# A graph attention layer: the residual added by VectorE from PSUM, and statistics over two interleaved rows

**Profiler page.** How to read it: one execution, slowest core, us unless ns; L and a number is a source line. 1 busy time by engine, 2 the same in 40 slices (tenths; PEclk the granted TensorE clock), 3 DMA queues, 4 the chain that set the end, 5 groups by cost and what they waited for, 6 DMA issues and landing times.

```text
span 742.5 us, 22145 instructions
## 1 busy us (share of the span) xinstructions
PE 659.2 (89%) x5575; PEld 584.2 (79%) x5575; DVE 598.1 (81%) x2578; ACT 580.8 (78%) x1676; POOL 493.4 (66%) x521
## 2 busy tenths in 40 slices
PE   1026988999999989999989999989999999999986
PEld 1015977988987878888978898877988988888854
DVE  3134667989988978999988989778999999989793
ACT  0015987998888978999969999877999999889632
POOL 3577777777777777777777777765777777772000
PEclk9999997999998998999999999989999999999998
DMA  1445777587776877777767778757777887786233
GB/s 32 67 115 136 175 166 170 121 187 184 179 184 159 186 181 163 177 177 180 177 160 181 179 184 188 183 134 163 190 184 181 185 192 183 175 187 163 71 89 77
DMA packets 211713, 118.14 MB, mean 159 GB/s; under 512 B 86619, under 2 KB 203388, under 8 KB 211568
## 3 DMA queue, kind: packets, MB, share of 16 engines
q1 hardware_dynamic: 194672, 82.96, 45.7%
q0 software_dynamic: 16896, 33.58, 21.4%
HBM read 89.68 MB, written 26.76 MB: 157 GB/s over the span
## 4 chain that ended last, share of the span: by engine, by line
PE 48%; SPq 19%; DMA 11%; issue 8%; DVE 8%; ACT 3%; POOL 2%; ACTq 0%; DVEq 0%; POOLq 0%
PE p_out L1214 10%; PE p_out L1217 9%; PE p_h L1234 9%; SPq L649 7%; PE p_att L1257 6%; PE p_src L1265 4%; DMA xs<-in_x_dram,idx 4%; PE p_att L1252 3%; SPq L646 3%; PE p_node L1270 3%; DMA xn<-in_x_dram 2%; SPq L636 2%; PE p_h L1240 2%; SPq L708 2%; SPq L655 2%
## 5 line engine op out<-in xcount | busy, mean ns | idle before, releaser
L748 POOL DMA_INDIRECT xs<-in_x_dram,idx x500 | 477.7, 955 | 163.8 <-issue 144.7
L1126 ACT ACTIVATE rs<-xs,negmean 128x128 f32<-128x128 f32 x500 | 160.7, 401 | 109.2 <-DVE negmean L879 104.0
L1217 PEld LDWEIGHTS p_out<-v,mask 128*100 128x100 f32 x944 | 121.5, 172 | 65.0 <-issue 64.4
L865 DVE BATCH_NORM_STATS2 moments<-xs 128x6 f32<-128x128 f32 x500 | 133.6, 282 | 43.6 <-DMA xs<-in_x_dram,idx 32.5
L1130 ACT ACTIVATE rn<-xn,negmean 100x128 f32<-100x128 f32 x500 | 158.9, 396 | 0.0
L1234 PE MATMUL p_h<-w_h,rsT 128*128 128x132 f32 x1000 | 143.6, 290 | 9.6 <-ACT efT L1163 9.6
L869 DVE BATCH_NORM_STATS2 moments<-xn 100x6 f32<-100x128 f32 x500 | 121.5, 277 | 35.0 <-DMA xn<-in_x_dram 34.5
L1234 PEld LDWEIGHTS p_h<-w_h,rsT 128*128 128x128 f32 x1000 | 130.9, 202 | 10.2 <-issue 10.2
L1214 PE MATMUL p_out<-xn,ident 100*100 100x512 f32 x236 | 132.0, 642 | 4.7 <-ACT o L1149 4.6
L1217 PE MATMUL p_out<-v,mask 128*100 128x128 f32 x944 | 127.3, 279 | 0.0
L1257 PE MATMUL p_att<-w_tgt,rnT 128*100 128x4 f32 x1000 | 108.3, 231 | 0.0
(11 more groups left out here) (122 smaller groups left out, 756.7 us busy)
## 6 DMA issues: line engine op xcount, KB each, us to landing
xn<-in_x_dram SPq DMA_DIRECT2D x125, 200.0 KB
out_dram<-o SPq DMA_DIRECT2D x125, 200.0 KB
ef<-in_edge_attr_dram SPq DMA_DIRECT2D x500, 32.0 KB
rel_row<-relative_node_scratch SPq DMA_DIRECT2D x125, 100.0 KB
xs<-in_x_dram,idx POOLq DMA_INDIRECT x500
same_as_before_scratch<-hs SPq DMA_DIRECT2D x4, 252.0 KB
flags<-same_as_before_scratch SPq DMA_DIRECT2D x25, 40.3 KB
hs<-in_dst_dram SPq DMA_DIRECT2D x1, 195.3 KB
```

Source lines behind the costliest of these rows:

```text
L748: gp.indirect_dma_start(out=xs[:, s.at % GB, i, :], out_offset=None, in_=x, in_offset=bass.IndirectOffsetOnAxis(ap=idx[:, b, u:u + 1], axis=0)
L865: nc.vector.bn_stats(flat[:, u, 0, :], xs[:, s.at % GB, i, :]).then_inc(stats_raw, 1)
L1126: last = nc.scalar.activation(rs[:, s.at % SHORT, i, :], xs[:, s.at % GB, i, :], ACT.Relu, scale=2.0, bias=negmean2[:, s.at % SHORT, i, 0:1])
L1217: last = nc.tensor.matmul(sums_bank[0:NT, i, :], mask[:, s.at % SHORT, i, :], v[:, s.at % SHORT, i, :], start=False, stop=i == GU - 1)
```

**Timings so far.**

- median of 3 runs: 736.92 us (736.57 to 741.36)
- the profiled execution: 744.2 us, span 742.5 us, mean granted clock of TensorE 0.964
- busy: TensorE (matmul): 659.2 us, 89%
- busy: VectorE: 598.1 us, 81%
- busy: ScalarE: 580.8 us, 78%
- busy: GpSimd: 493.4 us, 66%
- chain that ended last: PE 48%, DMA queue of SyncE 19%, DMA 11%, issue 8%, DVE 8%

**Reference program.**

```python
h = relu(layernorm(x))
hn = (h @ W_node.T).reshape(N, 4, 32); e = (edge_attr @ W_edge.T).reshape(E, 4, 32)
att = sum(concat([hn[src], hn[dst], e], -1) * a, -1)
att = where(att > 0, att, 0.2 * att)
m = maximum(segment_max(att, dst), 0.0)
ex = exp(att - m[dst])
denom = segment_sum(ex, dst) + (E - deg)[:, None] * exp(-m)
out = x + segment_sum((ex / denom[dst])[:, :, None] * hn[src], dst)
```

**Change tried.**

`sums` no longer multiplies the node rows by the identity; its four matmuls each start their own part of the bank. ScalarE's copy of the bank is gone: a new function `outputs` of VectorE adds the bank and the node rows, at the beginning of a step. The load that overwrites the node rows now waits for that add and not for the sums. `bn_stats`, which keeps count, mean and sum of squares of the even and of the odd elements apart, took one row at a time, and the two halves were then combined; now it takes two rows interleaved, so that the halves are the two rows. There are four such instructions a step in place of eight, and the combining falls away: from `means`, from `variances` (two instructions a batch in place of six), and the factor 2 from the relu. The new names `negmean`, `var`, `root` stand for `negmean2`, `var4`, `r4`.

```diff
-        moments = sb("moments", [P, BR, BU, 2, 2, 3])
+        moments = sb("moments", [P, BR, BU // 2, 2, 2, 3])
...
             def load_nodes(s):
                 b, us = place(s)
-                wait(sp, sums_done, s.value(1, 1 - LONG))
+                wait(sp, out_ready, s.value(1, 1 - LONG))
...
             def statistics(s, small_part):
...
-                flat = moments[:, b, :, :, :, :].rearrange("p u a c m -> p u a (c m)")
-                for i, u in enumerate(range(us.start, us.stop)):
-                    nc.vector.bn_stats(flat[:, u, 0, :], xs[:, s.at % GB, i, :]).then_inc(stats_raw, 1)
+                flat = moments[:, b, :, :, :, :].rearrange("p q a u m -> p q a (u m)")
+                for i in range(0, GU, 2):
+                    u = us.start + i
+                    nc.vector.bn_stats(flat[:, u // 2, 0, :],
+                                       xs[:, s.at % GB, i:i + 2, :].rearrange("p u d -> p d u")).then_inc(stats_raw, 1)
                     small_part(i)
+                    small_part(i + 1)
                 dve.wait_ge(node_loaded[s.at % LONG], s.turns(LONG, 16, 16))
-                for i, u in enumerate(range(us.start, us.stop)):
-                    nc.vector.bn_stats(flat[0:NT, u, 1, :], xn[:, b, u, :]).then_inc(stats_raw, 1)
+                for i in range(0, GU, 2):
+                    u = us.start + i
+                    nc.vector.bn_stats(flat[0:NT, u // 2, 1, :],
+                                       xn[:, b, u:u + 2, :].rearrange("n u d -> n d u")).then_inc(stats_raw, 1)
                     small_part(GU + i)
+                    small_part(GU + i + 1)
...
-                nc.vector.scalar_tensor_tensor(negmean2[:, s.at % SHORT, :, :], half[:, :, :, 0, 1], -1.0, half[:, :, :, 1, 1],
-                                               ALU.mult, ALU.subtract).then_inc(means_ready, 1)
+                nc.vector.tensor_scalar(negmean[:, s.at % SHORT, :, :, :], pairs, -1.0, None, ALU.mult).then_inc(means_ready, 1)
...
+            def outputs(s):
+                b, us = place(s)
+                dve.wait_ge(sums_done, s.value(1, 1))
+                wait(dve, out_stored[s.at % GB], s.turns(GB, 16))
+                nc.vector.tensor_tensor(o[:, s.at % GB, :, :], bank_of_sums(s)[0][0:NT, :, :], xn[:, b, us, :],
+                                        ALU.add).then_inc(out_ready, 1)
...
             def variances(s, n):
...
-                    nc.vector.tensor_tensor(r4[:, :, :], half[:, :, :, 0, 1], half[:, :, :, 1, 1], ALU.subtract).then_inc(rstd_steps, 1)
-                    nc.vector.tensor_tensor(var4[:, :, :], half[:, :, :, 0, 2], half[:, :, :, 1, 2], ALU.add).then_inc(rstd_steps, 1)
+                    nc.vector.tensor_scalar(var[:, :, :].rearrange("p (q u) a -> p q a u", u=2), moments[:, b, :, :, :, 2], 1.0 / D, EPS, ALU.mult, ALU.add).then_inc(var_ready, 1)
                 elif n == 1:
-                    dve.wait_ge(rstd_steps, k(2))
-                    nc.vector.tensor_tensor(r4[:, :, :], r4[:, :, :], r4[:, :, :], ALU.mult).then_inc(rstd_steps, 1)
-                    nc.vector.tensor_scalar(var4[:, :, :], var4[:, :, :], 4.0 / D, 4.0 * EPS, ALU.mult, ALU.add).then_inc(rstd_steps, 1)
-                elif n == 2:
-                    dve.wait_ge(rstd_steps, k(4))
-                    nc.vector.tensor_tensor(var4[:, :, :], var4[:, :, :], r4[:, :, :], ALU.add).then_inc(var4_ready, 1)
-                elif n == 3:
...
+                if within(t + -COPIED):
+                    outputs(t + -COPIED)
                 if within(t):
                     statistics(t, small_part)
...
-                    last = nc.scalar.activation(rs[:, s.at % SHORT, i, :], xs[:, s.at % GB, i, :], ACT.Relu, scale=2.0, bias=negmean2[:, s.at % SHORT, i, 0:1])
+                    last = nc.scalar.activation(rs[:, s.at % SHORT, i, :], xs[:, s.at % GB, i, :], ACT.Relu, bias=negmean[:, s.at % SHORT, i // 2, 0, i % 2:i % 2 + 1])
...
-                s = t + -COPIED
-                if within(s):
-                    act.wait_ge(sums_done, s.value(1, 1))
-                    wait(act, out_stored[s.at % GB], s.turns(GB, 16))
-                    nc.scalar.copy(o[:, s.at % GB, :, :], bank_of_sums(s)[0][0:NT, :, :]).then_inc(out_ready, 1)
...
             def sums(s):
...
-                pe.wait_ge(node_loaded[s.at % LONG], s.turns(LONG, 16, 16))
-                nc.tensor.matmul(sums_bank[0:NT, :, :], ident[0:NT, 0:NT], xn[:, b, us, :], start=True, stop=False)
                 pe.wait_ge(v_ready, s.value(1, 1))
                 for i in range(GU):
                     last = nc.tensor.matmul(sums_bank[0:NT, i, :], mask[:, s.at % SHORT, i, :], v[:, s.at % SHORT, i, :],
-                                            start=False, stop=i == GU - 1)
+                                            start=True, stop=True)
                 last.then_inc(sums_done, 1)
```

More of the change, by code:

```diff
@@ L497, in gat_layer @@
         efT = sb("efT", [P, SHORT, 2, P])
-        negmean2 = sb("negmean2", [P, SHORT, GU, 2])
+        negmean = sb("negmean", [P, SHORT, GU // 2, 2, 2])
         rs = sb("rs", [P, SHORT, GU, D])
@@ L503, in gat_layer @@
         v = sb("v", [P, SHORT, GU, D])
-        var4 = sb("var4", [P, BU, 2])
-        r4 = sb("r4", [P, BU, 2])
+        var = sb("var", [P, BU, 2])
+        root = sb("root", [P, BU, 2])
         tgt = sb("tgt", [NT, BU, H])
@@ L577, in gat_layer @@
         gathers_begun = sem("gathers_begun")
-        idx_ready, var4_ready, guess_ready, rstd_steps = sem("idx_ready"), sem("var4_ready"), sem("guess_ready"), sem("rstd_steps")
+        idx_ready, var_ready, guess_ready, rstd_steps = sem("idx_ready"), sem("var_ready"), sem("guess_ready"), sem("rstd_steps")
         tgt_steps, tgt3_ready, z3_done = sem("tgt_steps"), sem("tgt3_ready"), sem("z3_done")
@@ L766, in _ @@
             nc.vector.tensor_copy(pivot[:, :], dst_a[:, :].rearrange("p (c e) -> p c e", c=BC)[:, :, BL - 1]).then_inc(pivots_cast, 1)
-            nc.vector.memset(moments[:, :, :, :, :, :].rearrange("p b u a c m -> p (b u a c m)"), 0.0)
+            nc.vector.memset(moments[:, :, :, :, :, :].rearrange("p b q a u m -> p (b q a u m)"), 0.0)
             nc.vector.memset(headmask[:, :], 0.0).then_inc(pre, 1)
@@ L862, in statistics @@
                 dve.wait_ge(src_gathered[s.at % GB], s.turns(GB, 16 * GU, 16 * GU))
-                flat = moments[:, b, :, :, :, :].rearrange("p u a c m -> p u a (c m)")
-                for i, u in enumerate(range(us.start, us.stop)):
-                    nc.vector.bn_stats(flat[:, u, 0, :], xs[:, s.at % GB, i, :]).then_inc(stats_raw, 1)
+                flat = moments[:, b, :, :, :, :].rearrange("p q a u m -> p q a (u m)")
[3 more added lines that the diff above has]
+                                       xs[:, s.at % GB, i:i + 2, :].rearrange("p u d -> p d u")).then_inc(stats_raw, 1)
                     small_part(i)
+                    small_part(i + 1)
                 dve.wait_ge(node_loaded[s.at % LONG], s.turns(LONG, 16, 16))
-                for i, u in enumerate(range(us.start, us.stop)):
-                    nc.vector.bn_stats(flat[0:NT, u, 1, :], xn[:, b, u, :]).then_inc(stats_raw, 1)
+                for i in range(0, GU, 2):
+                    u = us.start + i
+                    nc.vector.bn_stats(flat[0:NT, u // 2, 1, :],
+                                       xn[:, b, u:u + 2, :].rearrange("n u d -> n d u")).then_inc(stats_raw, 1)
                     small_part(GU + i)
+                    small_part(GU + i + 1)
             def means(s):
                 b, us = place(s)
-                half = moments[:, b, us, :, :, :]
+                pairs = moments[:, b, us.start // 2:us.stop // 2, :, :, 1]
                 wait(dve, node_relu, s.value(1, 1 - SHORT))
-                dve.wait_ge(stats_raw, s.value(2 * GU, 2 * GU))
-                nc.vector.scalar_tensor_tensor(negmean2[:, s.at % SHORT, :, :], half[:, :, :, 0, 1], -1.0, half[:, :, :, 1, 1],
-                                               ALU.mult, ALU.subtract).then_inc(means_ready, 1)
+                dve.wait_ge(stats_raw, s.value(GU, GU))
+                nc.vector.tensor_scalar(negmean[:, s.at % SHORT, :, :, :], pairs, -1.0, None, ALU.mult).then_inc(means_ready, 1)
             def masks(s):
@@ L915, in variances @@
                 b, _ = batch_of(s)
-                half = moments[:, b, :, :, :, :]
-                k = lambda n: s.turns(GB, 4 + 3 * NEWTON, n)
                 if n == 0:
                     dve.wait_ge(means_ready, s.turns(GB, GB, GB))
-                    nc.vector.tensor_tensor(r4[:, :, :], half[:, :, :, 0, 1], half[:, :, :, 1, 1], ALU.subtract).then_inc(rstd_steps, 1)
-                    nc.vector.tensor_tensor(var4[:, :, :], half[:, :, :, 0, 2], half[:, :, :, 1, 2], ALU.add).then_inc(rstd_steps, 1)
+                    nc.vector.tensor_scalar(var[:, :, :].rearrange("p (q u) a -> p q a u", u=2), moments[:, b, :, :, :, 2], 1.0 / D, EPS, ALU.mult, ALU.add).then_inc(var_ready, 1)
                 elif n == 1:
```

(21 more changed lines are left out.)

**Outcome.** New time over old: 1.305, so slower.

The changed kernel took 969.36 us (median of 4 runs, 956.03 to 975.99), the one before 736.75 us: a ratio of 1.305, with an interval of 1.287 to 1.322. The profiled execution has a span of 954.3 us and a mean granted clock of 0.774, against 0.964 before.

A forecast was written before the change was run, and what follows sets the result against it. GpSimd's gathers were taken to bound the steady stretch at 5.0 us a step. GpSimd's shorter waits (9 us) plus TensorE catching up (5) minus VectorE's drain (3) gave about 10 us saved: 727 us, between 711 and 748.

The forecast's parts named there:

- the gathers bound the steady stretch: GpSimd's four gathers a step: a step can't be under 5.0 us, so a floor of 625 us stays.
- The rival: VectorE waiting for TensorE's sums each step: a ring may pass 5.0 us; 0.2 us a step, near 755 us; slower 0.21.
- VectorE comes out even: VectorE a step: an add of about 0.67 us against 0.6 us saved in statistics and some 0.1 us in variance.
- TensorE's relief: Residual's matmul off TensorE, 0.94 us a step: almost none of the 118 us can be had.
- catching up and the drain: TensorE with slack catches up, 9 us and another 5 us; VectorE's add in the final drain costs 3 us; about 10 us.
- The clock: Idler TensorE may run at half the clock more often; at 0.2 us a step near 755 us; slower by over 1% 0.21.

**Why the prediction was wrong.**

**The main cause.** The kernel lost 233 us because the add was put at the head of VectorE's step, where it waits for TensorE's sums: the statistics behind it, whose data had landed, waited too. That closed a ring over two steps, in which each waits for the one before it: means, relu, ScalarE's copy of the transposed edge rows (efT), TensorE's product of the source rows, transposes, sums, add, statistics, and the means again. With that one call moved to the end of the step, and all work the same, the kernel took 752.97 us in place of 969.36; the add's wait for the sums fell from 207 to 0.2 us. The node loads wait for the add in that kernel too, so they were not the cause. The Trainium skill, "TensorE: Matmul & The Clock Gate", section "Architectural detail: the array is 16× 32×32, not 1× 128×128", says that the queues of ScalarE and VectorE are strictly first in, first out. The traces agree: the statistics themselves waited only 22.3 us for their gathers, while the add in front of them held VectorE for 207 us.

**The step that failed: "the gathers bound the steady stretch".** The prediction took 5.0 us of gathers a step as what would set the pace after the change too, because each engine's work fitted into it. The floor was real: 112 gathers in 140 us before, and 111 with the add at the end of the step. But it is a floor, not a forecast. After the change a step took 7.0 us with no engine full, because a round of waits through three engines set the pace: one such round, walked in the trace, took 12.79 us for two steps, 6.4 a step. Sums of busy time do not see that; the round has to be walked, in each engine's own order.

**The rival was named and mis-sized.** The prediction did name a ring of sums, add, statistics, relu and transposes as the way to a slower kernel, at 0.2 us a step and 755 us. The change lost 2.0 us a step, ten times as much. The walk in the trace shows what the named ring lacked: ScalarE's copies and TensorE's product of the source rows stand between relu and transposes. With two of ScalarE's copies moved ahead of the relu the kernel took 885.56 us in one run, 84 us less, so they were on it.

**"VectorE comes out even" failed as well.** The saving in the statistics was reckoned from whole durations, eight times 0.282 against four times 0.41 us, which gave 0.6 us a step, with 0.1 us more from the variances. The duration was right (422 ns measured), but instructions that follow one another overlap. Two old ones and two new ones in the timelines, before and after:

```profile
345.72 0.47 DVE L869 BATCH_NORM_STATS2 moments<-xn 100x6 f32<-100x128 f32 x2
```
```profile
485.59 0.75 DVE L866 BATCH_NORM_STATS2 moments<-xs 128x6 f32<-128x256 f32 x2
```

A second old one adds 0.47 - 0.28 = 0.19 us, a second new one 0.75 - 0.42 = 0.33 us, so eight against four is about 1.5 against 1.3 us: some 0.2 us saved, not 0.6. The busy time of VectorE says the same: 598.1 us before and 582.0 us with only the statistics changed, 0.13 us a step saved in all. With the add at the end of the step it was 650.6 us, so the add cost 0.55 us a step, and VectorE ended 0.42 us a step above the kernel before. That is the likely reason why the kernel without the ring is still 2% slower than before: from one add at 203.81 us to the fifth one behind it at 229.60 it made 5 steps in 25.79 us, 5.16 each, over the gathers' 5.0, with VectorE half of the chain. This reading is from the trace; no run took VectorE's extra work away with the add kept, and TensorE's 40 us of waits for the later add may have a share.

**TensorE's relief was worth nothing**, as far as it was forecast: 118 us of matmuls off an engine that then waits buys no time. The forecast of about 10 us from catching up and the drain could not show under the ring, nor with the add at the end of the step, where VectorE was the limit.

**The clock** fell from 0.964 to 0.774, as the prediction named among the ways to a slower kernel. It is not the cause: with the matmul back on TensorE the clock was 0.876 and the time 1001.78 us; with the add at the end of the step and the light TensorE it was 0.92 and the time 752.97. Inside the ring it does cost: the transposing and multiplying part ran at 1.2 GHz after a wait (1.97 us for the eight matmuls of the product in a stretch at 0.50 of the full clock, 1.14 in one at 0.99). In the round that was walked, the way from the product to the next sums took 4.76 us with the product at 1.80 us; one step earlier, with the product at 1.14 us, it took 3.15 us (480.60 to 483.75). An estimate from these two is 11.2 us for the round at the full clock, 5.6 a step: still above the gathers' 5.0. How much of the 7.0 us a step the clock makes over the whole run was not separated. The two levels are those that the Trainium skill names in "TensorE: Matmul & The Clock Gate", section "What's actually happening"; the windows agree, with 0.99 and 0.50 of the full clock.

**The statistics are innocent.** Alone, they gave 737.38 us, 0.996 of the kernel before; the residual's part alone, with the old statistics, gave 945.51 us in one run.

**What to carry to other kernels.**

Before an operation moves to another engine, write down what stands behind it in that engine's order, and follow from there round to what it waits for: if the walk comes back in k steps, its length over k is a floor for a step, whatever the engines' sums say. Put an operation that waits for a late stage behind those that feed the early stages. And take the price of a small instruction in a row from the distance between neighbours, not from its duration.

**What the runs showed of the hardware that was not expected.**

- Statistics over two interleaved rows, read 512 bytes apart from element to element, took 422 ns for 256 elements, against 282 ns for 128 in one row: 140 ns for 128 more elements, 1.1 ns each. No run read 256 elements of one row to compare; two other VectorE instructions on fp32, of 512 and 400 elements (674 and 562 ns before the change), differ by 1.0 ns an element, so the wide stride cost little or nothing.
- An add of 512 elements with one operand in PSUM took 691 ns, 16 ns more than a weighting of as many elements (675 ns). The Trainium skill, "VectorE: DVE Perf Modes", section "⚠️ The TRN2 errata — SBUF-src ops pay a fixed extra latency per instruction", gives 691 ns for an fp32 add of two tensors with 512 elements; this trace agrees, for an add that reads PSUM.
- Part of an instruction's time is hidden behind its neighbour: a second statistics instruction of 128 elements added 0.19 us, where one alone takes 0.28 us, and a second one of 256 elements 0.33 us, where one alone takes 0.42 us.
